# Normalising stage with channels on partitions: mean taken out by a matmul, variance by another two steps after the square

### What is the reference?

```python
x = x + attention(_gn(x), mask, ln_gamma, ln_beta, Wq, Wk, Wv, Wb, Wg, Wout)
x = x + gated_conv(_gn(x), ...)

def _gn(v, G=32, eps=1e-5):          # 32 groups of 4 channels, over the whole image
    m, s = mean(g, axis=(1, 2, 4)), var(g, axis=(1, 2, 4))
    return (g - m) / sqrt(s + eps)

def attention(z, ...):
    zn = (z - mean(z, -1)) * rsqrt(var(z, -1) + 1e-5) * ln_gamma + ln_beta   # over 128 channels
    bias = transpose(zn @ Wb) + NEG * ~mask                                  # 4 heads
    q, k, v, g = zn @ Wq, zn @ Wk, zn @ Wv, zn @ Wg
    scores = q @ k.T / sqrt(32) + bias
    return (sigmoid(g) * softmax(scores) @ v) @ Wout
```

### What does the change do?

The stage keeps channels on partitions from its first transpose on. A step is now two image rows (512 positions), 128 steps. TensorE transposes raw blocks (four a step), VectorE applies the group norm as one scale and one shift per channel while it reads PSUM and puts the positions in order, and TensorE takes the channel mean out by a matmul with (identity - 1/128). ScalarE squares the result, TensorE averages the squares over channels by a matmul with 1/128, and ScalarE makes the reciprocal root by a logarithm and an exponential. VectorE multiplies by gamma and the root, GpSimd adds beta, and the sync engine stores. The averaging matmul of a step comes two steps after its square, with four buffers for squares. The negated bias is made for four steps at once, on four 32-column parts of the array, sent to DRAM, and read back in the order of the attention at the end of the stage. Loads are of eight rows at a time. The group statistics also produce the scale and shift per channel, with two more small matmuls. The old body of the normalising stage goes away as a whole (it stands in the listing above), and the diff leaves out most removed lines.

```diff
             ch.link(pool.memset(b["ident"][:, :], 0.0))
             ch.link(pool.memset(b["mean_w"][:, :], 1.0 / P))
             ch.link(pool.memset(b["half"][:, :], 0.5))
-            ch.link(pool.memset(b["pow"][:, :], -0.5))
+            ch.link(pool.memset(b["wbn"][:, :], 0.0))
             ch.step(pool.memset(b["acc"][:, :, :], 0.0))
             ch.step(pool.affine_select(out=b["ident"][:, :], in_=b["ident"][:, :], compare_op=ALU.not_equal,
                                        fill=1.0, base=0, pattern=[[-1, P]], channel_multiplier=1))
+            ch.link(pool.tensor_scalar(b["centre"][:, :], b["ident"][:, :], -1.0 / C, None, ALU.add))
+            pool.wait_ge(w_in, 16 * 11)
+            ch.link(pool.tensor_scalar(b["wbn"][:, 0:HEADS], b["wb"][:, :], -1.0, None, ALU.mult))
...
+        by_c = sb("st_byc", [P, 2, G, GC])
+        tot = sb("st_tot", [P, 2, G + 1])
+        rs = sb("st_rs", [P, 4, G + 1])
+        pc = ctx.enter_context(nc.psum_tensor("st_pc", [C, 2], F32))
...
+            ch.step(dve.tensor_tensor(me[:, 1, :], me[:, 1, :], mv[:, :, 1], ALU.add))
+            dve.tensor_copy(by_c[:, :, :, :], me[:, :, :].unsqueeze(3).to_broadcast([P, 2, G, GC])).then_inc(me_ready, 1)
             dve.wait_ge(sum_ready, 1)
-            ch.step(dve.tensor_copy(tot[:, :, :], ps[:, :, :]))
+            ch.step(dve.tensor_copy(tot[:, :, 0:G], ps[:, :, :]))
+            ch.step(dve.tensor_copy(tot[:, :, G], pc[:, :]))
...
+            ch.link(dve.tensor_copy(b["gn_col"][:, 0:1], rs[:, 0, G:G + 1]))
+            ch.link(dve.tensor_scalar(b["gn_col"][:, 1:2], rs[:, 1, G:G + 1], -1.0, None, ALU.mult))
+            ch.link(dve.tensor_scalar(b["mean0"][:, :].rearrange("p (g c) -> p g c", c=GC),
+                                      tot[:, 0, 0:G].unsqueeze(2).to_broadcast([P, G, GC]), 1.0, None, ALU.mult))
...
+            for a in range(2):
+                last = nc.tensor.matmul(pc[:, a:a + 1], by_c[:, a].rearrange("p g c -> p (g c)"), b["mean_w"][:, 0:1],
+                                        start=True, stop=True)
+            last.then_inc(sum_ready, 1)
...
+    RP = 2
+    W = RP * N
+    NS = N // RP
+    RING = 8
+    YC = 4
+    GROUP = 4
+    RS = GROUP * RP
+    JS = BW // GROUP
+    xv = d["x"][0].rearrange("r (b j) c -> (r b) (j c)", j=BW)
...
+        xt = [sb(f"no_x{s}", [P, BW, C]) for s in range(2)]
+        zt = [sb(f"no_z{s}", [P, W]) for s in range(RING)]
+        y = [sb(f"no_y{s}", [P, RS, BW, WB]) for s in range(2)]
+        sq = [sb(f"no_sq{s}", [P, W]) for s in range(4)]
+        rstd = [sb(f"no_r{s}", [P, W]) for s in range(2)]
+        eps = sb("no_eps", [P, 1])
+        bs = [sb(f"no_bs{s}", [P, W]) for s in range(2)]
         negm = sb("no_negm", [P, N])
...
+        zp = [pb(f"no_zp{k}", [P, W]) for k in range(2)]
+        yc = [pb(f"no_yc{k}", [P, W]) for k in range(YC)]
+        vp, bp = pb("no_vp", [P, W]), pb("no_bp", [P, W])
+        loaded = [sem(f"no_loaded{s}") for s in range(2)]
+        stored = [sem(f"no_stored{s}") for s in range(RING)]
+        bias_out = [sem(f"no_biasout{s}") for s in range(2)]
+        t_done, y_ready, c_done, sq_ready, v_done, r_ready, z_made, z_ready = (
+            sem(f"no_{x}") for x in ("t", "y", "c", "sq", "v", "r", "zm", "z"))
+        b_done, b_read, bias_in, neg_ready = sem("no_b"), sem("no_bread"), sem("no_biasin"), sem("no_neg")
+        eps_ready, log_ready = sem("no_eps"), sem("no_log")
+        sp_passed, pool_passed, dve_passed = sem("no_spp"), sem("no_poolp"), sem("no_dvep")
         block = ctx.enter_context(nc.Block())
+        def rows(eng, step):
+            lead = 3 * RING
+            turns = (NS - RING - lead) // RING
+            for i in range(lead):
+                step(i, i, 0)
+            with eng.Fori(0, turns) as m:
+                for u in range(RING):
+                    step(m * RING + (lead + u), lead + u, m)
+            for i in range(lead + turns * RING, NS + 14):
+                step(i, i, 0)
+        def group(u, m):
+            return m * (RING // GROUP) + u // GROUP
+        def within(i, u, back):
+            return u >= back and (not isinstance(i, int) or i - back < NS)
         @block.sync
         def _(sp):
+            def load(i, u):
+                k = u // GROUP % 2
+                sp.dma_start(xt[k][:, :, :].rearrange("p j c -> p (j c)"), xv[ds(i * (RP * WB), P), :]).then_inc(loaded[k], 16)
+            def store(i, u):
+                hold(sp, z_ready, i + 1, sp_passed)
+                sp.dma_start(d["znt"][:, ds(i * W, W)], zt[u % RING][:, :]).then_inc(stored[u % RING], 16)
+            def store_bias(i, u, m):
+                s = u // GROUP % 2
+                hold(sp, b_read, group(u, m) + 1, sp_passed)
+                for g in range(GROUP):
+                    sp.dma_start(d["bias"][:, ds((i - (GROUP - 1) + g) * W, W)], bs[s][g * 32:g * 32 + HEADS, :])\
+                        .then_inc(bias_out[s], 16)
+            for i in range(0, RING, GROUP):
+                load(i, i)
+            def step(i, u, m):
+                if u % GROUP == GROUP - 1 and (not isinstance(i, int) or i + RING < NS):
+                    hold(sp, t_done, i + 1, sp_passed)
+                    load(i + (RING - GROUP + 1), u + RING - GROUP + 1)
+                if within(i, u, 9):
+                    store(i - 9, u - 9)
+                if within(i, u, 13) and (u - 13) % GROUP == GROUP - 1:
+                    store_bias(i - 13, u - 13, m)
+            rows(sp, step)
             for s in range(RING):
...
+                sp.wait_ge(stored[s], NS // RING * 16)
             for s in range(2):
...
+                sp.wait_ge(bias_out[s], NS // GROUP // 2 * (GROUP * 16))
+            of = d["bias"].rearrange("h (b t m k) -> t m b h k", t=WT, m=BW // WT, k=N)
+            for j in range(WT):
+                for m in range(BW // WT):
+                    sp.dma_start(b["nbias"][m * WB:(m + 1) * WB, j, :, :], of[j, m]).then_inc(bias_in, 16)
+        @block.tensor
+        def _(pe):
+            def transposes(i, u, m):
+                if u % GROUP == 0:
+                    pe.wait_ge(loaded[u // GROUP % 2], m * 16 + u // RING * 16 + 16)
+                if u >= 2:
+                    pe.wait_ge(y_ready, i - 1)
+                for t in range(JS):
+                    last = nc.tensor.transpose(zp[u % 2][:, t * P:(t + 1) * P], xt[u // GROUP % 2][:, u % GROUP * JS + t, :],
+                                               b["ident"][:, :])
+                last.then_inc(t_done, 1)
+            def centre(i, u):
+                if u % GROUP == 0:
+                    pe.wait_ge(y_ready, i + GROUP)
+                if u >= YC:
+                    pe.wait_ge(z_made, i - (YC - 1))
+                two = y[u // GROUP % 2][:, u % GROUP * RP:(u % GROUP + 1) * RP].rearrange("c r j b -> c (r j b)")
+                nc.tensor.matmul(yc[u % YC][:, :], b["centre"][:, :], two, start=True, stop=True).then_inc(c_done, 1)
+            def variance(i, u):
+                pe.wait_ge(sq_ready, i + 1)
+                if u >= 1:
+                    pe.wait_ge(log_ready, i)
+                nc.tensor.matmul(vp[:, :], b["mean_w"][:, :], sq[u % 4][:, :], start=True, stop=True).then_inc(v_done, 1)
+            def bias(i, u, m):
+                pe.wait_ge(z_ready, i + 1)
+                if u >= GROUP:
+                    pe.wait_ge(b_read, group(u, m))
+                for g in range(GROUP):
+                    last = nc.tensor.matmul(bp[g * 32:(g + 1) * 32, :], b["wbn"][:, :], zt[(u - (GROUP - 1) + g) % RING][:, :],
+                                            start=True, stop=True, tile_position=(0, g * 32))
+                last.then_inc(b_done, 1)
+            def step(i, u, m):
+                if within(i, u, 0):
+                    transposes(i, u, m)
+                if within(i, u, 5):
+                    centre(i - 5, u - 5)
+                if within(i, u, 7):
+                    variance(i - 7, u - 7)
+                if within(i, u, 11) and (u - 11) % GROUP == GROUP - 1:
+                    bias(i - 11, u - 11, m)
+            rows(pe, step)
+        @block.scalar
+        def _(act):
+            def square(i, u):
+                act.wait_ge(c_done, i + 1)
+                if u >= 4:
+                    act.wait_ge(v_done, i - 3)
+                act.activation(sq[u % 4][:, :], yc[u % YC][:, :], ACT.Square).then_inc(sq_ready, 1)
+            def copy_bias(u, m):
+                s = u // GROUP % 2
+                act.wait_ge(b_done, group(u, m) + 1)
+                if u >= 2 * GROUP:
+                    act.wait_ge(bias_out[s], m * (RING // GROUP // 2 * GROUP * 16) + u // (2 * GROUP) * (GROUP * 16))
+                act.activation(bs[s][:, :], bp[:, :], ACT.Copy).then_inc(b_read, 1)
+            def reciprocal_std(i, u):
+                act.wait_ge(v_done, i + 1)
+                if u >= 2:
+                    act.wait_ge(z_made, i - 1)
```

(186 more changed lines are left out.)

### What does the profiler show before the change?

One profiled execution on the slowest core, in us unless ns is written; L12 is line 12 of the kernel. 1 busy time (PEld: TensorE's weight loads), 2 busy tenths in 40 slices (PEclk: granted clock), 3 DMA queues, 4 the chain that ended last, 5 costly groups with the idle time before them and its releaser, 6 DMA issues. The chain is left out here.

```text
span 3695.1 us, 100257 instructions
## 1 busy us (share of the span) xinstructions
PE 2942.1 (80%) x28704; PEld 2563.5 (69%) x28704; DVE 2528.2 (68%) x8215; ACT 2190.3 (59%) x5950; POOL 1845.8 (50%) x1899
## 2 busy tenths in 40 slices
PE   0167677999999999999999999908999998935565
PEld 0166666777777777777777777708999898934465
DVE  6899997788888888888888888855555555412222
ACT  0133333888888888888888888814556554512122
POOL 0377775354545454444444444446666666213444
PEclk9999999999999999999999999958999999968899
DMA  7444442233333333333333333348575758266644
GB/s 288 152 146 146 141 139 98 62 77 77 77 77 77 77 77 76 77 76 77 76 77 76 77 76 77 74 110 146 131 174 136 171 134 165 69 245 248 251 185 186
DMA packets 660449, 452.33 MB, mean 122 GB/s; under 512 B 312641, under 2 KB 591662, under 8 KB 653102
## 3 DMA queue, kind: packets, MB, share of 16 engines
q1 hardware_dynamic: 644174, 349.60, 37.3%
q10 hardware_dynamic: 16128, 100.67, 7.1%
HBM read 266.44 MB, written 170.06 MB: 118 GB/s over the span
## 5 line engine op out<-in xcount | busy, mean ns | idle before, releaser
L843 ACT ACTIVATE at_p<-at_p,at_top 128x256 f32<-128x256 f32 x2048 | 1018.6, 499 | 256.7 <-DVE at_top L756 226.4
L756 DVE CUSTOM_DVE_ANT_0 at_p<-at_s,nbias 128x256 f32<-128x256 f32 x2048 | 751.1, 414 | 276.6 <-issue 147.8
L1220 PE MATMUL cv_cp<-cv_tk,cv_xc 128*128 128x96 f16 (+1 forms) x4608 | 693.4, 260 | 97.6 <-DMA cv_xl<-cv_xc 73.2
L1220 PE MATMUL cv_cp<-cv_tk,cv_xl 128*128 128x36 f16 (+1 forms) x4608 | 623.6, 221 | 3.0 <-issue 3.0
L1220 PEld LDWEIGHTS cv_cp<-cv_tk,cv_xc 128*128 128x128 f16 x4608 | 549.5, 157 | 100.5 <-issue 97.6
L886 POOL TENSOR_TENSOR at_rb<-at_rec,half 128x256 f32<-128x256 f32 x256 | 158.3, 618 | 895.4 <-DVE at_rec L771 895.4
L1220 PEld LDWEIGHTS cv_cp<-cv_tk,cv_xl 128*128 128x128 f16 x4608 | 565.5, 154 | 6.8 <-issue 3.3
L676 PE MATMUL at_ptp<-ident,at_p 128*128 128x128 f32 x4096 | 531.5, 273 | 1.8 <-ACT at_pt L851 1.3
L676 PEld LDWEIGHTS at_ptp<-ident,at_p 128*128 128x128 f32 x4096 | 470.8, 141 | 29.3 <-ACT at_p L843 2.6
L843 ACT ACTIVATION_READ_ACCUMULATOR at_p<-at_p,at_top 128x1 f32 x2048 | 386.3, 189 | 0.0
L1196 POOL TENSOR_TENSOR cv_raw<-cv_raw,mean 128x1024 f32<-128x1024 f32 x80 | 240.6, 3007 | 259.3 <-DMA cv_raw<-x_halo 259.3
(11 more groups left out here) (155 smaller groups left out, 6182.0 us busy)
## 6 DMA issues: line engine op xcount, KB each, us to landing
cv_raw<-x_halo SPq DMA_DIRECT2D x80, 512.0 KB, 6.3
st_x<-in_x_dram SPq DMA_DIRECT2D x8, 4096.0 KB, 12.1
no_x<-in_x_dram SPq DMA_DIRECT2D x512, 64.0 KB
zn_transposed<-no_z ACTq DMA_DIRECT2D x64, 512.0 KB, 3.2
at_znt<-zn_transposed SPq DMA_DIRECT2D x256, 128.0 KB, 2.2
at_x<-in_x_dram SPq DMA_DIRECT2D x512, 64.0 KB
x_rows<-at_x SPq DMA_DIRECT2D x512, 64.0 KB
x_halo<-at_x SPq DMA_DIRECT2D x512, 64.0 KB
```

The lines of the kernel that those rows point to most:

```text
L756: last = dve.tensor_tensor_reduce(out=probs[u % 2][:, h, j, :], in0=s_ps[h][:, j, :], in1=b["nbias"][:, j, h, :], scale=1.0, scalar=3.0e38 ...
L843: last = act.activation(row, row, ACT.Exp, scale=-1.0, bias=top[u % 2][:, j, h:h + 1], accum_out=tot[u % 2][:, j, h:h + 1])
L1220: last = nc.tensor.matmul(to, blocks, taps, start=last is None, stop=(high == 1 and arow == 2 and side == 1))
```

### How fast was the old version?

| | before |
|---|---|
| median of three runs | 3701.35 us (3696.49 to 3702.3) |
| the profiled execution: time, span | 3696.89 us, 3695.1 us |
| busy share of the span: TensorE, its weight loads, VectorE, ScalarE, GpSimd | 80%, 69%, 68%, 59%, 50% |
| busy in 300 to 400 us, inside the normalising stage: TensorE, VectorE, ScalarE, GpSimd | 70.02, 92.09, 38.24, 73.61 us of 100 |
| granted TensorE clock and mean DMA share in that stretch | 1.00, 0.44 |

### What was expected?

TensorE was expected to be nearly always busy in the new stage: 128 steps 352 us, filling and draining 12, bias and statistics 5, so 369 against 476 us, a gain near 107; 3595 us predicted, range 3550 to 3670 us.

### Did it help?

New time over old: 0.9643, so faster.

| | before | after |
|---|---|---|
| median of four runs | 3701.68 us (3696.49 to 3702.3) | 3566.6 us (3562.61 to 3578.31) |
| ratio | | 0.9643, 95% interval 0.9619 to 0.9667 |
| the profiled execution: time, span | 3696.89 us, 3695.1 us | 3562.61 us, 3560.8 us |

What follows compares the result with a forecast made beforehand.

Steps and rivals of the forecast that it cites:

- the mechanism: Normalising stage: VectorE, busy 92 of 100 us, sets the pace; the work moves to TensorE, expected nearly always busy.
- What the old stage lost: Old normalising stage: part of VectorE's 92 busy us of 100 is held up beside GpSimd; four rows take 7.43 us.
- The price of the new step: TensorE, two rows: transposes 0.52 us, two matmuls 1.76 us, bias 0.27 us; together 2.55 us, taken as 2.75 us.
- a float matmul taken as two records that overlap: Centring and averaging on TensorE: the second record adds 0.22 us per 256 columns, so 512 columns take 0.88 us.
- The 0.20 us between 2.55 and 2.75: New stage's step on TensorE: summed to 2.55 us, taken as 2.75 us with little weight loading exposed.
- Filling and the end: New stage's ends: filling and draining some 12 us; bias through DRAM and extra statistics about 5 us over the old tail.
- 476 for 64 steps: Old normalising stage: 64 steps of four rows at 7.43 us make 476 us of the span.
- Two steps of distance: New stage: they let TensorE transpose and centre while ScalarE works, so TensorE is nearly always busy.
- The strongest way to the other side: New stage: TensorE keeps the old pace, step 4.8 us, 614 us in all, ending near 3855 us; slower given 0.10.

### Why was the prediction right, and by how much each step of it was off?

The prediction was 3595 us in a range of 3550 to 3670 us, faster with 0.88; measured were 3566.6 us, from 3701.7. It had the mechanism and undersized the gain, 107 us for 135.

*The main cause.* The normalising stage went from a limit on VectorE, busy 92 us of 100 and 7.4 us for four rows, to one on TensorE, 2.59 us for two. From the first transpose to the last the old stage ran from 156.5 to 622.3 us, 465.8 us; from the first centring matmul to the last the new one takes 329.2 us. That is 137 us less, about the measured gain of 135. TensorE could take the two dense matmuls (1.72 us for two rows) because its other work there shrank: the bias from 1.7 to 0.25 us and the transposes from 0.98 to 0.43 us; its busy time for two rows went from 2.6 to 2.46 us. That TensorE sets the new pace is shown from both sides: it is busy 95 us of 100 in the stage, doing each transpose twice made the step 0.32 us longer although ScalarE was busy only 68 us of 100 there and VectorE 49, and with its wait for a centring buffer removed, by swapping VectorE's two operations, the step falls to 2.41 us at 100 us of 100.

*What the old stage lost.* The prediction said that VectorE was partly held up beside GpSimd. This is shown: five scalings took 3.40 us beside GpSimd's pass of 2.35 us, and 1.37 us at the end of the stage, where that pass had run out. Most scalings took 335 ns even then; the longest took 2399 ns, as long as GpSimd's pass (2345 ns) and a little more, and an estimate from the mean of 731 ns is that one in five was that long. With that pass moved to VectorE the longest scaling took 348 ns, the mean 339, and the kernel before took 3664.8 us instead of 3699.2, in spite of the pass more. The Trainium skill, "SBUF — State Buffer", section "SBUF: two separate sides", calls the port pair that the two engines share an exclusive lock which an instruction holds to its end; these rows agree with it. In the new stage VectorE's two passes, which read PSUM, take 807 and 744 ns on average and at most 811 and 752 ns, while GpSimd is busy 60 us of 100 adding beta: none of them is held up that way. That the source in PSUM is the reason was not tried. Moving GpSimd's pass was worth 34 us, so this part alone does not explain the gain of 135.

*The price of the new step.* The prediction summed four transposes, two matmuls on 512 columns and a quarter of the bias to 2.55 us from rows of the attention stage, and took 2.75 us. In the trace the work starts 0.43 us apart for four transposes, 0.86 us for each dense matmul and 1.0 us for the bias of four steps, 2.40 us, and 2.41 us is the step where TensorE never waits. The sum was 0.15 us high, 0.09 of it in the transposes (0.52 forecast, 0.43 measured), the rest in small parts (1.76 for 1.72 and 0.27 for 0.25); a float matmul taken as two records that overlap was right, 0.88 for 0.86. The 0.20 us between 2.55 and 2.75, for which the prediction named no wait, comes near the 0.18 us by which the step of 2.59 exceeds 2.41. That is luck: the 0.18 us were a wait for a centring buffer that the prediction did not have. Forecast 352 us for 128 steps, measured 329 from the first centring to the last, 23 us less.

*Filling and the end.* The prediction counted 12 us to fill and drain and 5 us for the bias and the statistics on top of the old tail, and nothing for the old stage's own start. That is the step that was wrong: the old stage needed 21.4 us from its first load to its first transpose, as the data had to pass GpSimd and VectorE; the new one reaches its first centring matmul after 10.2 us. The new end is longer, 28.8 us from the last centring matmul to the attention against 18.3 us from the last transpose, so the two ends together gave 0.7 us back (21.4 + 18.3 - 10.2 - 28.8) instead of costing 17 us. These 18 us and the 23 us of the steps, less the 10 us by which the old steps had been counted too long (476 for 64 steps; 466 from the first transpose to the last, 63 steps and a little), are the 30 us by which the stage gained more than the 107 us forecast (137.5 us).

*Two steps of distance.* The prediction said that they let TensorE be nearly always busy. True that some distance is needed: with the averaging in the step of its square the kernel took 3681.1 us. But two were not needed and not free: with the averaging one step behind its square the kernel took 3539.2 us. With the order of VectorE as written the pass that releases a centring buffer came too late once in four steps, and TensorE waited 0.56 us there. With that pass ahead of the scale and shift, two steps gave 3542.3 us. About 25 us were left in the change for this.

*The strongest way to the other side* was TensorE at the pace of the old stage, where eight transposes took 1.97 us; it would have made 3855 us. It did not come: in the new stage a transpose takes 276 ns on average and not 421, except in its first 4 us. The prediction gave no reason from the rows why it would not; the better pace was taken over from the attention, and held.

### What carries over to other kernels?

Ask of a two-engine step what each engine does while the other holds it up: here VectorE looked 92% busy, and about 2 us of its 7.4 us step were waiting inside an instruction beside GpSimd; the longest record of a group shows what its mean hides. A reduction over partitions by a matmul can pay even on 512 float columns if TensorE has room in that stage or its other work there can be made cheaper, as the bias was here (1.7 to 0.25 us for two rows); price it from a dense float matmul of the same kernel, by start to start and not by the length of a record. When an engine that works in order is the limit, try one step between a producer and its consumer before two (here the second cost 27 us), and on the other engines do first what gives a buffer back to it (here 24 us).

### What did the runs show that had not been expected?

The transposes in the tile view of the kernel before (shortest, median, longest in ns, first and last start):

```profile
L362 PE MATMUL no_zp<-ident,no_n x512: 417/421/477, 156.5 to 622.3; 128*128 128x128 f32 x171
```

The same of the change:

```profile
L384 PE MATMUL no_zp<-ident,no_x x512: 272/273/476, 140.2 to 463.4; 128*128 128x128 f32 x171
```

At the end of the new stage a fall does show. The windows of the change, with the granted clock behind the five busy times:

```profile
480.00:485.00 5.00, 1.96 (x10) 0.30 (x10) 1.79 (x3) 2.19 (x4) 4.16 (x3) 1.00 0.38 142
485.00:490.00 5.00, 1.07 (x8) 0.16 (x8) 0.00 (x0) 0.60 (x1) 0.00 (x0) 0.61 0.20 66
490.00:495.00 5.00, 0.00 (x0) 0.00 (x0) 0.00 (x0) 0.00 (x0) 0.00 (x0) 0.50 0.47 131
...
500.00:505.00 5.00, 1.57 (x4) 1.30 (x5) 1.00 (x1) 0.00 (x0) 0.00 (x0) 0.50 0.38 116
```

```profile
640.58 1.22 PE L629 MATMUL at_s<-at_znt,wq 128*128 128x256 f32 x2 [4.32 <-DMA at_znt<-zn_transposed]
```

```profile
640.00:645.00 5.00, 4.42 (x13) 3.77 (x14) 0.42 (x1) 2.26 (x3) 0.00 (x0) 1.00 0.35 107
```

The same work took the same time at readings of 0.50 and 1.00, so a reading of 1.00 does not rule out the level of 1.2 GHz. That the old stage's transposes ran at that level fits these rows, and is not shown by them.
